# A spread count that falls from element to element, in an eight-core deformable-attention and mixture-of-experts kernel

**Profile.** How to read it: one execution, slowest core, us unless ns; L and a number is a source line. 1 busy time by engine, 2 the same in 40 slices (tenths; PEclk the granted TensorE clock), 3 DMA queues, 4 the chain that set the end, 5 groups by cost and what they waited for, 6 DMA issues and landing times.

```text
span 413.2 us, 10283 instructions; the slowest of 8 cores (407.6 to 413.2 us)
## 1 busy us (share of the span) xinstructions
PE 351.0 (85%) x3054; PEld 223.2 (54%) x3054; DVE 331.1 (80%) x726; ACT 277.3 (67%) x384; POOL 201.2 (49%) x189
## 2 busy tenths in 40 slices
PE   2526867868878999999999999999999998979794
PEld 2314334534445556565666666666765565757563
DVE  2494786787888999999989889899798789997653
ACT  1127998999988989868869769888797831211110
POOL 2015044322853484458464745582639627655413
PEclk9975959999989999999999999999999999998979
DMA  7478788989994995686467726994675411200000
GB/s 171 125 210 224 214 252 183 262 204 260 217 225 137 198 239 169 161 231 188 113 197 190 199 79 178 197 216 157 176 208 168 105 39 32 60 0 26 2 25 26
DMA packets 29549, 64.69 MB, mean 157 GB/s; under 512 B 6965, under 2 KB 15957, under 8 KB 29495
## 3 DMA queue, kind: packets, MB, share of 16 engines
q1 hardware_dynamic: 28684, 64.01, 59.7%
q10 hardware_dynamic: 811, 0.02, 0.1%
HBM read 60.16 MB, written 2.49 MB: 152 GB/s over the span
## 4 chain that ended last, share of the span: by engine, by line
PE 50%; DVE 16%; issue 15%; ACT 10%; DMA 5%; ACTq 1%; DVEq 1%; POOL 1%; POOLq 0%; SPq 0%
PE expert_ps L1727 11%; PE gather_ps L1565 11%; PE spread_ps L1546 4%; PE misc L1606 4%; DMA clip_r<-units_ix 3%; ACT clip_r L905 3%; PE misc L1679 3%; PE misc L1587 3%; PE spread_ps L1727 3%; DVE clip_d L1083 2%; PE misc L1620 2%; ACT clip_r L911 2%; PE expert_ps L1722 2%; DVE prod_v L1233 2%; DMA boff_sb<-in_boff_col 2%
## 5 line engine op out<-in xcount | busy, mean ns | idle before, releaser
L905 ACT ACTIVATE clip_r<-clip_r,cons 128x1024 f32<-128x1024 f32 x96 | 108.5, 1144 | 5.6 <-DMA clip_r<-units_ix 5.6
L911 ACT ACTIVATE clip_r<-clip_r 128x1024 f32<-128x1024 f32 x96 | 99.5, 1054 | 1.7
L831 POOL TENSOR_TENSOR sum_v<-sum_v,prod_v 128x512 f32<-128x512 f32 x56 | 72.7, 1310 | 33.2 <-DVE prod_v L1233 32.8
L1083 DVE TENSOR_SCALAR clip_d<-spread_ps 128x1024 f32<-128x1024 f32 x64 | 77.8, 1216 | 9.2 <-PE spread_ps L1546 9.1
L1565 PE MATMUL gather_ps<-clip_r,dkv 128*32 128x256 f32 x768 | 58.9, 392 | 11.9 <-ACT clip_r L911 7.4
L823 POOL TENSOR_TENSOR gathered<-gathered,q_x 128x512 f32<-128x512 f32 x24 | 30.9, 1292 | 52.8 <-ACT gathered L922 52.8
L1727 PE MATMUL expert_ps<-we_hi,mx_lo 128*128 128x512 f32 x104 | 52.7, 507 | 0.0
L1546 PE MATMUL spread_ps<-pos,spread 128*128 128x256 bf16 x256 | 40.6, 283 | 7.2 <-DVE clip_d L1083 7.2
L1727 PE MATMUL expert_ps<-we_lo,mx_hi 128*128 128x512 f32 x104 | 42.5, 408 | 0.0
L1727 PE MATMUL expert_ps<-we_hi,mx_hi 128*128 128x512 f32 x104 | 42.4, 408 | 0.0
L1352 DVE SCALAR_TENSOR_TENSOR acc<-expert_ps,gate,acc 128x256 f32<-128x256 f32 x68 | 32.5, 481 | 12.0 <-PE expert_ps L1727 7.5
(11 more groups left out here) (148 smaller groups left out, 667.1 us busy)
## 6 DMA issues: line engine op xcount, KB each, us to landing
clip_r<-units_ix SPq DMA_DIRECT2D x96, 512.0 KB, 6.5
x_sb<-in_x SPq DMA_DIRECT2D x8, 256.0 KB, 6.8
gathered<-in_we SPq DMA_DIRECT2D x4, 512.0 KB, 7.0
stream<-in_x SPq DMA_DIRECT2D x8, 256.0 KB, 6.6
out<-stream SPq DMA_DIRECT2D x8, 256.0 KB, 2.3
ctx_sb<-in_ctx SPq DMA_DIRECT2D x8, 120.0 KB, 7.0
pr_part<-pr_parts SPq DMA_DIRECT2D x24, 40.0 KB, 2.8
wkv_sb<-in_wkv SPq DMA_DIRECT2D x1, 512.0 KB, 6.9
```

The source lines that it names most:

```text
L831: nc.gpsimd.tensor_tensor(s, s, prod_v[:, (m - HP) % VB, :], ALU.add).then_inc(sum_v_done[m % HP], 1)
L905: nc.scalar.activation(clip_of(b, u), clip_of(b, u), ACT.Relu, bias=rowc(R_RAMP), scale=-1.0).then_inc(relu_done, 1)
L911: nc.scalar.activation(clip_of(b, u), clip_of(b, u), ACT.Relu, bias=1.0, scale=-1.0).then_inc(cap_done, 1)
L1083: nc.vector.tensor_scalar(clip_of(b, u), spread_ps[:, :], 0.0, 1.0, ALU.max, ALU.min).then_inc(bound_done, 1)
```

**Starting point.**

| | before |
| --- | --- |
| time, median of 3 runs | 414.26 us (412.62 to 414.69) |
| the profiled execution's own time | 414.81 us |
| span of the profiled core (7, the slowest) | 413.2 us |
| spans of the eight cores | 407.6 to 413.2 us |
| TensorE matmul busy | 351.0 us (85%) |
| VectorE busy | 331.1 us (80%) |
| ScalarE busy | 277.3 us (67%) |
| GpSimd busy | 201.2 us (49%) |
| chain that ended last | TensorE 50%, VectorE 16%, issue 15%, ScalarE 10%, DMA 5% |

**Reference program.**

```python
x = x + xattn(ctx, ctx, layernorm(x))        # positions ix = ((mod(ref + off + loc, len)/119*2 - 1 + 1)*120 - 1)/2
#   i0 = floor(ix), dx = ix - i0
#   sk = 0.5*((1-dx)*K[i0] + dx*K[i0+1]);  sv likewise from V
#   scores = q.sk/4;  attn = softmax over the 5 positions;  ctx = attn.sv;  Wo, bo
x = x + ffn(layernorm(x))                    # 8 experts, the top 2 by softmax of a router, weighted and added
```

**Patch.** The number of units on the spread path falls from element to element: 10, 9, 8, 7, 7, 7, 6, 6 (60 in all) where it was 8 in each (64 in all). The units on the fetch path are 10, 11, 12, 13, 13, 13, 14, 14 (100 in all, 96 before). The lists `DIRECT` and `RAMPED` become one list for each element, the helpers count through them, and the DRAM scratch has room for all rows. VectorE builds ten pieces of the spread matrix in the setup in place of eight. The tables of moments are new for every element.

```diff
-DIRECT = (1, 3, 7, 9, 11, 15, 17, 19)
-RAMPED = tuple(u for u in range(UNITS) if u not in DIRECT)
-ND, NR = len(DIRECT), len(RAMPED)
-DROWS = GH * ND
-RUNS = ((3, 0, 1, 5), (1, 0, 2, 3), (1, 1, 2, 2), (0, 0, 1, 5), (2, 0, 1, 5))
+DIRECT_UNITS = (10, 9, 8, 7, 7, 7, 6, 6)
+MOST = max(DIRECT_UNITS)
+DROWS = GH * MOST
+RUNS = ((3, 0, 1, 5), (1, 2, 1, 1), (1, 0, 4, 2), (1, 1, 2, 2), (0, 0, 1, 5), (2, 0, 1, 5))
 ROW_UNITS = [HG * (k + step * n) + g for g, k, step, count in RUNS for n in range(count)]
+DIRECT = [sorted(ROW_UNITS[:count]) for count in DIRECT_UNITS]
+RAMPED = [[u for u in range(UNITS) if u not in direct] for direct in DIRECT]
...
 DIFFER = {
     0: {
-        "setup_spread": (-41.75, -33.5, -30.25, -16.75, -11.25, -6.5, 0.5, 3), "load_first": -45.25,
+        "setup_spread": (-43.25, -42.5, -38.5, -38.25, -34, -29.5, -27.25, -25, -19.75, -17.75), "load_first": -56.75,
...
-        "spread": (-5.25, -0.5, 8.25, 9.5, 12.5, 14.5, 16.75, 17.75),
+        "spread": (-38, -36.75, -36.25, -28.25, -26.25, -24.25, -23.5, -20.75, -19.25, -17.75),
...
-        "gather": (4, 6, 8.5, 10.5, 10.5, 13, 14.75, 17.5, 20, 20.75), "gather_out": (8, 19.75, 21.5),
+        "gather": (-34.5, -34, -27, -25.75, -25, -22.25, -19.75, -18.5, -17.75, -16.75),
+        "gather_out": (-26.5, -20.25, -16), "times_q": (-31, -18.75, -13.25), "store_ix": -51.5, "positions": -40.5,
...
     7: {
-        "queries": (-1.5, -1), "queries_out": (1.75, 2.5), "spread": (2.75, 4, 4.75, 6.25, 11.75, 14.5, 16.25, 18.75),
+        "queries_out": (12.25, 15.75), "spread": (14, 19, 21.5, 25.5, 30, 31.75),
...
         def clip_of(b, u):
 
-            return clip_d[:, place(b, u) % CD, :] if u in DIRECT else clip_r[:, place(b, u) % CR, :]
+            return clip_d[:, place(b, u) % CD, :] if u in DIRECT[b.n] else clip_r[:, place(b, u) % CR, :]
...
-                sp.dma_start(pos[b.par][0:3 * DROWS, :], ix_parts[0:DROWS, :, :]).then_inc(pos_loaded[b.par], 16)
+                direct_rows = GH * DIRECT_UNITS[b.n]
+                sp.dma_start(pos[b.par][0:3 * direct_rows, :], ix_parts[0:direct_rows, :, :]).then_inc(pos_loaded[b.par], 16)
...
-                sp.dma_start(bass.AP(units_ix.tensor, b.par * NR * GH * Q, [[Q, NR * GH], [1, Q]]), ix[DROWS:POS, :]
+                first = GH * DIRECT_UNITS[b.n]
+                sp.dma_start(bass.AP(units_ix.tensor, (b.par * POS + first) * Q, [[Q, POS - first], [1, Q]]), ix[first:POS, :]
```

More of the change, by code:

```diff
@@ L153 @@
[L153 to L164, removed]
@@ new lines @@
+    "context": -39.25, "context_out": -40.25, "keys_values": (-37.75, -32.75), "differences": -33,
+    "queries": (-29, -29), "queries_out": (-27.5, -26.75), "spread": (-25, -23.75, -20.25, -18.75, -11.5, -10.5, -5.75),
+    "bound": (-27, -24.5, -21.5, -17, -11.75, -9.75, -2.25),
+    "fetch": (-31, -29.25, -27, -23.75, -18.5, -14.75, -13.75, -13.5, -12, -11.5, -11, -10.75, -9.5),
+    "relu": (-25.75, -25, -22.5, -22.5, -18, -15, -13.25, -12.25, -10.25, -9.5, -2.5, -2.5, 0.25),
+    "cap": (-25.25, -20.75, -19.5, -17.75, -17.5, -14.75, -12, -10.5, -10.25, -4, -2, 0, 0.25),
@@ new lines @@
+        "keys_values": (-53.25, -46.25), "differences": -45.75, "queries": (-45.25, -40), "queries_out": (-41, -41),
+        "spread": (-38, -36.75, -36.25, -28.25, -26.25, -24.25, -23.5, -20.75, -19.25, -17.75),
+        "bound": (-40.5, -35.5, -28.75, -27, -24, -21, -20, -18.5, -18, -16.75),
+        "fetch": (-38, -38, -38, -36.5, -36.25, -34, -25.75, -25.25, -24.75, -23.25),
+        "relu": (-37.25, -37, -36.25, -31, -25.5, -25.5, -22.75, -21.5, -21.25, -18.5),
+        "cap": (-36.75, -35.25, -31.75, -29.5, -24, -22.5, -22.5, -19.75, -19.5, -18.5),
@@ new lines @@
+        "moe_inverse": 36.25, "moe_weights": 36.75, "best": 37.25, "chosen": 41.5, "others": 44.25, "gate": 44.5,
+        "expert": (42.25, 43, 45.75, 48.75, 51.5, 52.25, 55, 56),
+        "weigh_job": (46, 47, 50, 51.25, 50.5, 52.5, 58.75, 61), "add_parts": (56.5, 59.5), "add_experts": 60.75,
+        "key_out": (-27.75, -24.5, -21.5, -20.75, -17.5, -17.25, -16),
+    },
+    1: {
+        "norm_stats": -66.75, "norm": -57.5, "norm_apply": -64.75, "x_transpose": -58, "xn_t_out": -59.75,
+        "xn_split": -47.25, "xn_upper": -42.75, "xn_lower": -45.5, "offsets": -57.5, "position_start": -57,
+        "position_turns": -56.75, "position_modulo": -54, "position_below": -53.75, "position": -54.75,
+        "position_hi": -54.5, "position_rest": -49.25, "position_mid": -53.25, "position_low": -41.75, "context": -70.5,
+        "context_out": -60, "keys_values": (-50.75, -47.75), "differences": -43, "queries": (-41.25, -40.25),
+        "queries_out": (-38, -36.5), "spread": (-37.25, -36.5, -31, -28, -24.75, -23, -20.5, -15.5, -14.25),
+        "bound": (-36.5, -35.25, -30.25, -23.75, -23, -21, -18, -15.5, -12.75),
+        "fetch": (-42.5, -40.5, -36.75, -36.75, -32.75, -32.75, -32.5, -31, -26.25, -21, -16.5),
+        "relu": (-35.75, -33.5, -33.5, -32.5, -29.5, -22.25, -22.25, -20, -18.5, -15.5, -13.5),
+        "cap": (-33.75, -33.25, -31.5, -29.5, -24.75, -21, -20, -18.25, -17.25, -15.25, -10.75),
+        "gather": (-32.75, -28.25, -26.75, -24.5, -22.5, -18.25, -15.75, -14.75, -14.25, -11.75),
+        "gather_out": (-23.5, -15.25, -12.75), "times_q": (-17, -16.5, -12.75), "store_ix": -44.5, "positions": -41.25,
+        "head_weights": 7.25, "load_stream": -31.75, "store": 88.25, "score": (-11.25, -11.25, -10.25, -8.5),
+        "soft_top": -9, "soft_less": -9, "exponentials": -5, "soft_total": -7.75, "soft_inverse": -7.75,
+        "soft_weights": -3, "prob_hi": -3, "prob_rest": -0.25, "prob_mid": 1, "prob_low": 1.75,
+        "weights": (10, 13, 14, 15.25, 18.25, 20.75, 21.75, 23, 23.25, 28.75),
+        "times_v": (10.5, 12, 13, 14, 17.75, 18.75, 22.75, 24, 26.5, 29.75),
+        "add_values": (8, 8.75, 11.25, 12.75, 13.25, 21.25, 28, 29.25), "fold": 31.5, "project": (32.5, 32.5),
+        "residual": -11.5, "finish": 33.25, "moe_stats": 34.5, "moe_moments": 36.75, "moe_norm": 39.75,
+        "moe_apply": 39.25, "moe_transpose": 39.5, "mx_t_out": 40.75, "mx_split": 41.75, "mx_upper": 48.5,
+        "mx_lower": 45, "router": 42.5, "logits_add": 41.75, "logits_max": 44.5, "logits_less": 45.5,
+        "moe_exponentials": 47.25, "moe_total": 45.5, "moe_inverse": 46, "moe_weights": 46.75, "best": 49.5,
+        "chosen": 50.25, "others": 50.25, "gate": 54, "expert": (50.75, 54, 57.5, 59.5, 60.25, 64.25, 67.75, 69.75),
+        "weigh_job": (54.5, 57.25, 58, 61.5, 63, 67.75, 71.25, 71.5), "add_parts": (59.25, 64.75), "add_experts": 83.75,
+        "key_out": (-30.5, -23.5, -18.75, -18.25, -14.5, -13.25, -11.25),
+    },
@@ new lines @@
+    2: {
+        "norm_stats": -62.5, "norm": -54, "norm_apply": -58.25, "x_transpose": -57.75, "xn_t_out": -55,
+        "xn_split": -55.5, "xn_upper": -46, "xn_lower": -39.5, "offsets": -50.75, "position_start": -47.5,
+        "position_turns": -47.25, "position_modulo": -45, "position_below": -44.25, "position_wrap": -44,
+        "position": -45, "position_hi": -43.25, "position_rest": -43, "position_mid": -40.25, "position_low": -40.75,
+        "context": -65, "context_out": -60.25, "keys_values": (-48, -46.5), "differences": -41,
+        "queries": (-41.25, -35.5), "queries_out": (-34.5, -31.75),
+        "spread": (-33.25, -32, -27.75, -21.75, -19.25, -17.5, -12, -8.5),
+        "bound": (-32, -30.75, -26, -21, -20.5, -19, -10, -8.25),
+        "fetch": (-36.5, -34.5, -34.25, -33.25, -32.5, -30.5, -27, -27, -17, -15.75, -15.75, -15.5),
+        "relu": (-33.25, -28.75, -28.5, -24, -23.75, -23, -22.25, -20.25, -16.5, -13.5, -10.5, -7.5),
+        "cap": (-29.75, -28.75, -27, -23.75, -23.5, -23, -19.5, -19.5, -12.5, -11, -9.25, -6),
+        "gather": (-31.5, -24.75, -23, -19.75, -18, -16.5, -11.75, -9, -7.75, -6.25), "gather_out": (-22, -12.25, -5.5),
+        "times_q": (-15.75, -13.5, -13), "load": -86, "store_ix": -41.5, "positions": -35.75, "head_weights": 12.5,
+        "load_stream": 20, "store": 105.5, "score": (-4, -3, -3, -2.5), "soft_top": -2.25, "soft_less": -1.75,
+        "exponentials": 2.25, "soft_total": 0, "soft_inverse": 7, "soft_weights": 10, "prob_hi": 13.25,
+        "prob_rest": 10.25, "prob_mid": 16.75, "prob_low": 11,
+        "weights": (16, 18.5, 22.25, 23, 24, 25, 27.75, 30.5, 32.75, 34.5),
+        "times_v": (16.5, 20, 21.75, 23, 24.75, 25.5, 26.5, 30.25, 34, 34.25),
+        "add_values": (21.75, 24.25, 24.25, 24.5, 26.75, 27.25, 32.25, 33.75), "fold": 33.75, "project": (39.5, 40),
+        "residual": 24.25, "finish": 42.25, "moe_stats": 45.25, "moe_moments": 46.25, "moe_norm": 44, "moe_apply": 50,
+        "moe_transpose": 51.25, "mx_t_out": 51.5, "mx_split": 52.5, "mx_upper": 51.75, "mx_lower": 51.25,
+        "router": 52.75, "logits_add": 53.5, "logits_max": 56.75, "logits_less": 56.75, "moe_exponentials": 58,
+        "moe_total": 60.75, "moe_inverse": 63.75, "moe_weights": 65.5, "best": 66, "chosen": 66.25, "others": 68,
```

(106 more changed lines are left out.)

264 lines of the change are left out of this document (72 added, 192 removed).

**Outcome.** Run time went down by 1.2%.

The changed kernel took 410.34 us (median of 11 runs, 407.17 the fastest) against 414.31 us for the kernel before (median of 11). The ratio is 0.9882, with a 95% interval of 0.9855 to 0.9909: 1.2% faster, 0.0118 x 414.3 = 4.9 us. It goes by the runs in the chip's faster state alone, nine of the changed kernel's eleven. The profiled execution took 407.29 us; its slowest core, 3, has a span of 405.7 us, and the eight spans reach from 398.2 to 405.7 us.

A forecast was written before the change was run, and what follows sets the result against it. ScalarE was taken to bound the front (80 to 130 us) and TensorE the stretch around 200 us. Gains of 3 us at the front and 5 us later made 8 us, so 406 us, range 399 to 415 us.

The forecast's parts named there:

- ScalarE's lead is worth perhaps half, 3 us: Elements 0 and 1: three more spread units save ScalarE 6.6 us, of which perhaps half, 3 us, reaches the end.
- Of TensorE's 7.9 us I count 5: Elements 3 to 7: seven units leaving the spread path save TensorE 7.9 us, of which 5 us reach the end.
- The last stretch is a chain and keeps its waits: Last stretch: a chain through several engines keeps its waits, so only 5 of TensorE's 7.9 us count.
- an order that doesn't fit the chip: Engine orders: full TensorE waits for six late ramps, 2.2 us each, some 419 us; chance 0.18 of over 0.5% slower.

**Why the prediction was right in direction and too large in size.**

The prediction was 406 us, a gain of 8 us made of 3 us at the front and 5 us in the later elements; the measured gain is 4.9 us, by the ratio of 0.9882.

**The main cause.** The gain comes from the first two elements: three of their units went from the fetch path (a DMA brings the ramp, ScalarE clips it) to the spread path (TensorE spreads it, VectorE clips it), in an order made for that. When the first two elements alone were given 10 and 9 spread units, with 8 in all others, the kernel took 413.4 us where the new order with 8 everywhere took 424.3 us, although TensorE then had three units more to spread; in both, the moments of six steps, their places in the engines' orders, were set anew for the counts. The 10.9 us were won early: on the average of eight cores the first of these kernels was 12.3 us ahead after the gathers of three elements and 10.6 us at the last gather. Taking seven units off TensorE in elements 3 to 7 as well gave 413.0 us, no measurable difference. Counts and order go together: the falling counts in the old order brought nothing (424.2 us against 422.2 us for 8 units there), and the new order with 8 units brought nothing either (424.3 us).

How the three units act is shown only in part. In the kernel before ScalarE was busy 20.0 of 20 us on all eight cores from 80 to 100 us; in the changed kernel its first clip comes 3.1 us earlier (34.3 against 37.4 us), and TensorE's gathers wait 2.9 us for its clips where they waited 7.4 us. But in the pair of kernels above ScalarE was not full: with 8 units it was busy 77.6 of the 90 us from 40 to 130 us. The three units also take three fetches away, and TensorE's granted clock over the first 130 us rose with them, from 0.89 to 0.95 in that pair and from 0.91 to 0.96 from the kernel before to the changed one. No run parts ScalarE's load from these two.

**"ScalarE's lead is worth perhaps half, 3 us": right sign, size not settled.** The average core's 8.6 us of the profiled executions hold a lead of 5.6 us after three elements, but 4.0 us of it stand at the first gather already (38.6 against 42.6 us), which the order gives: with 8 units in the new order the first gather comes at 38.0 us. After two elements the lead was 2.4 us.

**"Of TensorE's 7.9 us I count 5": this is the step that missed, as far as the runs show.** The seven units taken off TensorE in the later elements were to bring 5 us; added to a kernel with the front changed, they moved it from 413.4 to 413.0 us. In the changed kernel the stretch from the third element's gathers to the last gather is only 1.3 us shorter (202.3 against 203.6 us, average of eight cores). TensorE's busy time in it fell by 2.6 us and not by 7.9 (194.6 against 197.2 us), as the new order puts other work there, and its idle time rose from 6.4 to 7.7 us. TensorE busy 29.2 of 30 us around 200 us was read as TensorE being the limit by itself; VectorE was busy 27.0 us there. What kept the seven units from paying is not shown. In the pair with and without them the moments of the six steps differ too: the stretch came out 7.9 us shorter with them and the front 5.3 us longer, so what they could bring at best stays open.

**"The last stretch is a chain and keeps its waits": nearly so.** From the last gather to the end the average core took 70.6 us, 72.4 before. Part of this went with the granted clock. Three cores of the changed kernel (3, 4 and 7) had the clock at 1.00 from 370 to 390 us and took 69.3 us from the last gather to the end, the five others, at 0.91, 71.4 us; in the kernel before all eight cores were at 0.84 to 0.93 there. Core 7 and then core 0 of the changed kernel, the stretch from 370 to 390 us (TensorE, weight loads, VectorE, ScalarE, GpSimd, clock, DMA share, GB/s):

```profile
370.00:390.00 20.00, 17.82 (x84) 12.91 (x83) 12.73 (x41) 3.11 (x7) 8.13 (x8) 1.00 0.04 14
```

```profile
370.00:390.00 20.00, 17.82 (x77) 13.19 (x76) 13.80 (x45) 3.50 (x9) 6.82 (x7) 0.91 0.04 14
```

The busy time is the same, 17.82 us, and the core with the lower clock got seven matmul records fewer done in it. The chain of core 0 shows which (start, duration, engine, tile and line):

```profile
379.67 0.59 ACT mx_t L1016
380.64 0.44 DVE upper L1300
381.27 1.27 POOL mx_lo L831
382.68 0.38 PE expert_ps L1740
383.06 1.79 PE expert_ps L1745 x6
...
385.30 2.36 PE expert_ps L1745 x6
387.66 0.23 PE spread_ps L1740
387.89 1.39 PE spread_ps L1745 x6
```

While ScalarE, VectorE and GpSimd prepare the last experts, TensorE has only eight small matmuls to do, 1.03 us between pauses of 0.93 and 1.25 us; the two groups of six matmuls after that take 1.79 and 2.36 us, and from the third group on 1.39 us. The Trainium skill, page "TensorE: Matmul & The Clock Gate", Part 1, says that the array's clock has a half-rate level which it falls to after idleness; the trace of core 0 agrees, 2.36 against 1.39 us for the same six matmuls. But core 7 made the same pauses (0.93 and 1.25 us), kept 1.00, and its two groups took 1.41 and 1.40 us, so the pauses alone do not decide it; what does stays open.

**What was left out: the time is that of the slowest of eight cores.** Over 33 runs of the kernel before and 9 of the changed kernel the average core went from 410.4 to 403.4 us, 7.0 us less, and the slowest core from 413.1 to 407.9 us, 5.1 us less. That the average comes close to the 8 us predicted is luck, as the parts of that sum were not what it took them for. The cores lie further apart than before: the slowest is 4.5 us above the average, where it was 2.7 us. The rows of one core, on which the sum rested, can't show this. In the profiled execution of the changed kernel one thing that parts them for a while is seen on its slowest core, 3, and its fastest, 7. VectorE's timeline on core 3 (start, duration, engine, line, operation, idle time before it and what ended it):

```profile
89.35 0.69 DVE L1251 TENSOR_TENSOR sum_v<-misc,gathered 128x512 f32<-128x512 f32 x1
92.48 0.75 DVE L1106 BATCH_NORM_STATS2 stats<-x_sb 128x6 f32<-128x256 f32 x2 [2.44 <-DMA x_sb<-in_x]
```

and on core 7:

```profile
86.86 0.69 DVE L1251 TENSOR_TENSOR sum_v<-misc,gathered 128x512 f32<-128x512 f32 x1 [0.59 <-PE misc L1605]
87.47 0.74 DVE L1106 BATCH_NORM_STATS2 stats<-x_sb 128x6 f32<-128x256 f32 x2
```

On core 3 VectorE stands 2.44 us for the load of `x` of an element ahead; on core 7 the load has landed. Core 3 was 2.5 us later than core 7 before this step (89.35 against 86.86 us), and is 5.0 us later at it (92.48 against 87.47 us). Over the whole execution such waits come to 4.7 us on core 3 and 3.1 us on core 7, while the two end 7.5 us apart, so they are at most a part of it. That the tighter new order is what lets such late loads through to the end is argued from this, not shown.

**The rival: an order that doesn't fit the chip.** The prediction's other way out was a full TensorE waiting for ramps that come late, because each engine keeps to an order made with other durations than the chip's; it would end at 419 us. It did not happen in the changed kernel, but the price was real and set too low. With the moments of six steps set so that fetches had 4.0 us to land, four kernels took 431 to 451 us; with 6.5 us, three of the same four took 413 to 424 us. ScalarE's waits for fetches fell with it, on the slowest core from 15.5 to 8.4 us with 8 units in the new order.

**What to carry to other kernels.**

Balance work between engines by stretch, not over the whole: a unit of work goes to whichever engine has room in that part of the span, and that can differ from element to element. Here only the front's units could be shown to pay, so price each stretch by a run of its own. Where every engine runs a fixed order, a new split needs a new order, and a test that changes one without the other measures the mismatch. A chain on one core is not the metric when the time is that of the slowest of eight: look at how far apart the cores lie as well.

**What the runs showed of the hardware that was not expected.**

In the last 70 us of a core the granted clock went with 2.1 us (69.3 us at 1.00, 71.4 us at 0.91 from 370 to 390 us) between cores of one execution of one program, though the pause before the last experts was the same on core 0 (0.91) and core 7 (1.00).

The broadcast fetch of 512 KB lands in 5.5 us on the median of the changed kernel and 6.5 us before. An order that allowed it 4.0 us made ScalarE wait for 8.5 to 19.9 us in all on the slowest core (four kernels); one that allowed 6.5 us and was otherwise made the same way, 1.0 to 8.4 us (five kernels).
